# A slot-to-row table with per-tile gathers and scatters in two expert mixtures, and a respaced schedule in the second attention

## The chip, the cores and the metric

The kernel is one program on one core of a Trainium2 chip. Its metric is device time in microseconds for one execution. TensorE is called PE, VectorE DVE, ScalarE ACT, GpSimd POOL; SP is the queue of SyncE, which issues DMAs.

## What is computed

Two pre-norm layers over 2 x 1024 tokens of 256 channels, all in float32; each layer is an attention and a mixture of experts, both added to the stream X. The second attention is causal, with 16 query heads on 4 key groups from a latent of 64, rotary parts, and softmax. The mixture is where most of the change is:

```python
scores = jax.nn.softmax(t @ gate_w.T, axis=-1)          # 2048 tokens, 16 experts
weights, indices = jax.lax.top_k(scores, TOP_K)          # TOP_K = 2
y = jnp.zeros_like(t)
for e in range(N_EXPERTS):
    w_e = jnp.sum(jnp.where(indices == e, weights, 0.0), axis=-1)
    y = y + _swiglu(t, w1[e], w3[e], w2[e]) * w_e[:, None]
z = _swiglu(t, sw1, sw3, sw2)                            # shared expert, two halves
return (y + z).reshape(shape)
```

## The kernel before

Each engine has its own program, written out by hand in one function per engine block; semaphores tie them together. Stages follow one another: first attention, mixture of layer 0, second attention, mixture of layer 1.

**Mixture** (`experts` on PE, ACT, DVE and SP, `route` on POOL). X is normalised to XN (`layer_norm`, on DVE with a square root from ACT), transposed to XT on PE, and 16 logits per token are taken. The shared expert is 32 units, 16 token tiles by 2 halves. A unit or tile q is `up` (two products with 352 columns into bank b), `silu` on ACT, `hidden` on DVE, `turn_h` (transposes), `turned_h` on ACT, `down`, and then `shared_out` on DVE, which adds into X, or `tile_out`, which copies an expert tile's result to ys. PE goes ahead by q: up(q), turn_h(q-1), down(q-2). The first NSH = 28 units run while DVE works out the routing between them; then come NTILE = 48 tiles of 128 slots, each owned by one expert (its number is loaded into a register), and NTAIL = 4 shared units.

Routing gives each token two slots (`slot`). POOL scatters XN's rows to `slots` in DRAM, 32 indirect DMAs of 128 rows. SP then loads tile after tile from `slots` into xs, four tiles ahead, and stores ys to `outs`, two buffers. When all 48 tiles are stored, POOL gathers both results of each token tile back, 32 indirect DMAs into yg, and DVE adds them to X with the token's weight (two operations for each of 16 tiles). In layer 0 the next layer norm follows behind each fourth tile.

```python
sp.wait_ge(m["scattered"], 16 * 2 * NT)
for g in range(4):
    load(g, g)
```

**Second attention** (`attention1` on all engines). It runs through 4 groups of heads by 2 batches (n), and for each n two pairs (p) of 16 units or slots s. A unit is a 128-row block of queries for one head. `scores(s)` on PE, `row_max(s)` on DVE, `probs(s)` on ACT; some slots later `turned(u)` transposes its probabilities into banks 4 and 5, in groups of up to four tiles that ACT and DVE take in turn; `values` multiplies with the latents. Units from 8 on are wider than a bank: 5 to 8 tiles of keys, two groups each. Bank 7 (`psX`) serves everything else: Q and K chunks for the next pair or n (Qa, Qb, K), output rows O0 to O3, weights A and V. A chunk in it is read by ACT (`plain`), turned on DVE (`rotate`), summed on POOL (`summed`), then split into a high part (`high_part`, ACT) and a low part (`low_part`, POOL). Tables say what stands at which slot: `TURN_AT`, `VALUES_AT`, `VALUES_END`, `SUMS_AT`, `NORMED_AT` and `X1_AT`. Reciprocals of the row sums go to DRAM and back as a broadcast (`norm_rows` on SP): SP sends the rows, waits for them to land, and sends two broadcasts.

## Time and profile before

| what | us |
|---|---|
| median of 3 runs | 2004.12 (1996.85 to 2005.5) |
| profiled execution, its time | 2001.28 |
| its span, first to last instruction | 1999.4 |
| PE / DVE / ACT / POOL busy | 1710.6 / 1033.7 / 755.0 / 512.9 |
| second attention | 859 to 1697 |
| mixture of layer 0, of layer 1 | 559 to 858, 1697 to 1999 |

Busy time is that in which an engine executes; a DMA's issue is not in it, but POOL's indirect DMAs are, since POOL works on them. In a row, out<-in names what is written and read, L is the line of the kernel, x the count, and a bracket at the end is the idle time ahead, with what ended it. The granted clock is PE's share of its full speed (2.4 GHz).

### The profile page before, as it was taken

To read this page: it belongs to the slowest core of one execution; us is meant where nothing else is said; L and a number is where in the kernel's file an instruction comes from. 1 tells how busy PE (TensorE), PEld (TensorE's weight loads), DVE (VectorE), ACT (ScalarE), POOL (GpSimd) and SP (SyncE) were. 2 spreads that over 40 slices of the span, in tenths; PEclk is the share of its full clock that TensorE was granted. 3 is DMA by queue.
4 is the path that set the end of the run, shared out by engine and by line. 5 is a ranking of instruction groups with operands and counts; after the bars stand their busy time and mean duration, and the time that the engine had idled before them with its cause. 6 is when DMAs were issued, how large, how long until landed. Compare 5 with 4: busy or idle time off the path is not lost.

```text
span 1999.4 us, 30561 instructions
## 1 busy us (share of the span) xinstructions
PE 1710.6 (86%) x9200; PEld 1130.1 (57%) x9201; DVE 1033.7 (52%) x2013; ACT 755.0 (38%) x1646; POOL 512.9 (26%) x504
## 2 busy tenths in 40 slices
PE   4888888898879899568899989998999996889991
PEld 3544454454567566335666656665666675666660
DVE  6655655665355222645656565656565652542223
ACT  1034333344422222126454545554555552222220
POOL 2000000000005000654535443534354530060006
PEclk9699999999959899769999999999999998699995
DMA  4233321233362222400210021001100101622224
GB/s 126 55 90 85 91 63 44 69 84 90 127 196 71 80 89 87 143 3 9 34 17 12 12 36 17 12 12 36 17 12 12 34 12 14 196 85 78 90 81 129
DMA packets 114528, 127.39 MB, mean 64 GB/s; under 512 B 52908, under 2 KB 98092, under 8 KB 113420
## 3 DMA queue, kind: packets, MB, share of 16 engines
q1 hardware_dynamic: 108268, 109.12, 21.3%
q0 software_dynamic: 6144, 16.79, 2.6%
q8 instruction: 65, 1.06, 0.3%
q14 instruction: 51, 0.42, 0.1%
HBM read 62.54 MB, written 29.49 MB: 46 GB/s over the span
## 4 chain that ended last, share of the span: by engine, by line
PE 63%; DVE 13%; issue 8%; DMA 7%; POOL 6%; ACT 2%; SPq 1%; DVEq 0%; ACTq 0%; POOLq 0%
PE PS L1441 8%; PE PS L1587 8%; PE PS L1477 6%; PE PS L1612 5%; PE PS L1599 5%; PE PS L1542 4%; PE PS L1270 4%; DVE MXP L908 3%; POOL slots L556 3%; PE PS L1562 3%; PE PS L1306 3%; PE PS L1290 3%; PE PS L1351 2%; DMA rows<-rc 2%; PE PS L1330 1%
## 5 line engine op out<-in xcount | busy, mean ns | idle before, releaser
L1150 DVE TENSOR_REDUCE mneg<-PS 128x1 f32<-128x128 f32 (+7 forms) x256 | 193.3, 756 | 251.1 <-PE PS L1590 248.7
L659 ACT ACTIVATE PT<-PS 128x1024 f32<-128x1024 f32 (+1 forms) x192 | 153.7, 809 | 220.7 <-PE PS L1294 132.1
L770 ACT ACTIVATE P<-PS,mneg 128x128 f32<-128x128 f32 (+7 forms) x256 | 189.7, 741 | 100.8 <-DVE mneg L1150 98.5
L908 DVE TENSOR_REDUCE MXP<-PS 128x4 f32<-128x512 f32 x288 | 188.9, 687 | 41.5 <-PE PS L1272 40.0
L1599 PE MATMUL PS<-ident,P 128*128 128x128 f32 x1152 | 177.7, 280 | 36.7 <-DVE PT L1157 29.1
L1270 PE MATMUL PS<-KS,QS 128*128 128x512 f32 (+3 forms) x384 | 154.4, 457 | 29.7 <-DVE MXP L908 17.9
L778 ACT ACTIVATE PT<-PS 128x512 f32<-128x512 f32 (+1 forms) x192 | 104.3, 543 | 192.7 <-PE PS L1599 191.7
L1477 PE MATMUL PS<-W,hT 88*128 (+1 forms) x640 | 170.4, 389 | 3.6 <-ACT hT L718 1.8
L1587 PE MATMUL PS<-KH,QH 128*128 128x512 f32 (+3 forms) x384 | 158.2, 467 | 12.0 <-issue 8.6
L706 ACT ACTIVATE sg<-PS 128x176 f32<-128x176 f32 x160 | 50.8, 318 | 302.9 <-PE PS L1441 302.9
L1542 PE MATMUL PS<-XT,WQ 128*128 128x512 f32 x256 | 136.0, 657 | 32.9 <-ACT r L756 22.2
L1599 PEld LDWEIGHTS PS<-ident,P 128*128 128x128 f32 x1152 | 126.1, 143 | 54.0 <-DVE PT L1157 35.8
L583 POOL TENSOR_TENSOR F<-r,rope 128x512 f32<-128x512 f32 x80 | 117.1, 1464 | 151.2 <-ACT r L756 151.2
L1009 DVE TENSOR_TENSOR hb<-sg,PS 128x176 f32<-128x176 f32 x160 | 54.0, 338 | 188.5 <-PE PS L1464 130.3
L1441 PE MATMUL PS<-W,xTs 128*128 x384 | 139.7, 487 | 9.2 <-issue 9.0
L563 POOL DMA_INDIRECT yg<-outs,slot x64 | 61.6, 963 | 327.1 <-DMA outs<-ys 308.1
L1612 PE MATMUL PS<-PT,CA 128*64 128x256 f32 (+1 forms) x1280 | 142.7, 365 | 0.8 <-DVE PT L1157 0.8
L1290 PE MATMUL PS<-QS,KS 128*128 128x512 f32 (+2 forms) x384 | 119.4, 397 | 12.9 <-DMA QS<-mh 12.6
L586 POOL TENSOR_TENSOR F<-F,r 128x512 f32<-128x512 f32 x80 | 103.0, 1288 | 86.2 <-DVE r L1143 85.2
L556 POOL DMA_INDIRECT slots<-XN,slot x64 | 62.4, 975 | 238.7 <-DVE slot L1076 219.8
L1477 PEld LDWEIGHTS PS<-W,hT 88*128 88x128 f32 x640 | 109.8, 191 | 22.2 <-issue 12.6
L1270 PEld LDWEIGHTS PS<-KS,QS 128*128 128x128 f32 x384 | 78.8, 207 | 74.3 <-DVE MXP L908 59.5
(159 smaller groups left out, 3027.7 us busy)
## 6 DMA issues: line engine op xcount, KB each, us to landing
W<-in_w_dram SPq DMA_DIRECT2D x6, 2816.0 KB
QS<-QKs SPq DMA_DIRECT2D x128, 128.0 KB, 2.4
KS<-QKs SPq DMA_DIRECT2D x128, 128.0 KB, 2.4
xs<-slots SPq DMA_DIRECT2D x96, 128.0 KB, 2.0
outs<-ys SPq DMA_DIRECT2D x96, 128.0 KB, 1.7
NB<-rows SPq DMA_DIRECT2D x128, 64.0 KB, 3.5
slots<-zeros SPq DMA_DIRECT2D x1, 6144.0 KB, 20.4
wqn<-in_wqn_dram SPq DMA_DIRECT2D x5, 512.0 KB, 4.5
```

Source lines behind the costliest of these rows:

```text
L659: nc.scalar.activation(PT[:, s % 4, :, lo:QC], PS[:, 2 * (s % 2):2 * (s % 2) + 2, lo:QC], ACT.Exp, scale=0.25).then_inc(a0["probs"], 1)
L770: nc.scalar.activation(P1[:, s % 4, 0:unit_width(s)], scored, ACT.Exp, bias=mneg1[:, s % 4:s % 4 + 1], accum_out=sum1[:, j % 2, 2 * h + i: ...
L908: nc.vector.reduce_max(MXP[:, h, 4 * u:4 * u + 4], PS[:, 4 + i % 2, :].rearrange("p (b k) -> p b k", k=P), AXX).then_inc(a0["max_taken"], 1)
L1150: nc.vector.reduce_max(mneg1[:, s % 4:s % 4 + 1], scored, AXX, negate=True).then_inc(a1["maxed"], 1)
L1270: last = nc.tensor.matmul(out, QS[:, par, h, qt * P:(qt + 1) * P], KS[:, par, h, k0 * P:(k0 + blocks) * P], start=True, stop=not diag)
L1290: last = nc.tensor.matmul(PS[:, bank, wide(lo):QC], KS[:, par, h, kt * P:(kt + 1) * P], QS[:, par, h, qc * QC + wide(lo):(qc + 1) * QC], s ...
L1441: last = nc.tensor.matmul(PS[:, b, 0:2 * HID], x[kc], w[kc], start=(kc == 0), stop=(kc == 1))
L1477: last = nc.tensor.matmul(PS[:, 6 + b, 0:D], hT[:, b, half, :], w[half], start=(half == 0), stop=(half == 1))
L1542: last = nc.tensor.matmul(bank, WQ[:, heads + "ab".index(use[1]), kc, :], XT[:, kc, lo:lo + QC], start=(kc == 0), stop=(kc == 1))
L1587: nc.tensor.matmul(PS[:, bank, at:at + width], q[:, p, h, queries], k[:, b, k0:k0 + width], start=start, stop=(q is QL and bank != parts[- ...
L1599: last = nc.tensor.transpose(PS[:, 4 + t % 2, k * P:(k + 1) * P], P1[:, u % 4, (k0 + k) * P:(k0 + k + 1) * P], ident[:])
L1612: last = nc.tensor.matmul(psO[64 * h:64 * h + 64, lo:2 * P], CA[:, b * TB + kt, :], PT1[:, j % 2, h, kt, lo:2 * P], start=(kt == 0), stop= ...
```

## The change

**Mixture.** The slots are no longer filled by scatters. From its slot each token gets a tile g (`gf`) and a place in it (`rf`). DVE writes one-hot matrices, `oneR` for the place and, over 48 tiles, `Mv` with the token's number and its weight; on PE 2 x 16 products (`invert`) sum them to a table with, for each slot, the number of its token and the weight. From it come `src_row` (row 0 is zeros, for empty slots) and `dst_row` (empty slots go to rows behind the results). XN is stored whole in `xrows`; POOL gathers each tile's rows into xs and scatters each tile's results, weighted in `tile_out`, to their tokens' rows in `yrows`. ys has four buffers. When all are there, SP loads both results of a token tile with one plain DMA into yg (8 buffers), and DVE adds them. NTAIL goes from 4 to 12, so 20 shared units stand ahead of the tiles and 12 behind; `combine(i)` stands between them. On SP the results' loads now come ahead of the wait for the last `up` and of the attention's weights. SP's loop over tiles is gone and DVE's is written out. In `layer_norm` the root is three Newton steps on DVE.

**Second attention.** Every unit is turned three slots behind its scores (before: two from unit 8 on). Bank 7 is used at even slots only (`X1_AT`); high and low parts follow three slots behind, and ACT reads the new chunk ahead of that. The last `values` and what hangs on it come a slot later.

```diff
-    TURN_AT.setdefault(_u + (3 if _u < 8 else 2), []).append(_u)
+    TURN_AT.setdefault(_u + 3, []).append(_u)
-VALUES_AT = {8: (0, 0, 2), 12: (1, 0, 4), 16: (2, 0, 6), 19: (3, 0, 4), 21: (3, 4, 8)}
+VALUES_AT = {8: (0, 0, 2), 12: (1, 0, 4), 16: (2, 0, 6), 20: (3, 0, 4), 22: (3, 4, 8)}
...
-NORMED_AT = {11: 0, 14: 1, 18: 2, 23: 3}
-X1_AT = [{0: "O1", 2: "Qa0", 3: "Qb0", 5: "O2", 7: "Qa1", 8: "Qb1", 10: "O3", 13: "V"},
-         {0: "A", 1: "K0", 3: "Qa0", 4: "Qb0", 6: "K1", 8: "Qa1", 9: "Qb1", 14: "O0"}]
+NORMED_AT = {11: 0, 14: 1, 18: 2, 24: 3}
+X1_AT = [{0: "O1", 2: "Qa0", 4: "Qb0", 6: "O2", 8: "Qa1", 10: "O3", 12: "Qb1", 14: "V"},
+         {0: "A", 2: "K0", 4: "Qa0", 6: "Qb0", 8: "K1", 10: "Qa1", 12: "Qb1", 14: "O0"}]
...
-NTAIL = 4
+NTAIL = 12
...
+                sp.wait_ge(LN[1 + 2 * layer]["xn"], NT)
+                sp.dma_start(xrows[layer][1:1 + T, :].rearrange("(t p) d -> p t d", p=P), XN[:]).then_inc(m["xn_out"], 16)
+            def results(m, layer):
+                for b in range(4):
+                    sp.wait_ge(m[f"stored{b}"], 16 * NTILE // 4)
+                for i in range(NT):
+                    if i >= 8:
+                        sp.wait_ge(m["added"], 2 * (i - 7))
+                    rows = yrows[layer][0:2 * T, :].rearrange("(j t p) d -> t p j d", j=2, p=P)
+                    sp.dma_start(yg[:, i % 8], rows[i]).then_inc(got[i % 8], 16)
...
+            def route(m, layer):
+                def gather(g):
+                    nc.gpsimd.indirect_dma_start(xs[:, g % 4, :], None, xrows[layer], bass.IndirectOffsetOnAxis(src_row[:, g:g + 1], 0)).then_inc(m[f"xs{g % 4}"], 16)
+                def scatter(g):
+                    pool.wait_ge(m["y"], NSH + g + 1)
+                    nc.gpsimd.indirect_dma_start(yrows[layer], bass.IndirectOffsetOnAxis(dst_row[:, g:g + 1], 0), ys[:, g % 4, :], None).then_inc(m[f"stored{g % 4}"], 16)
+                pool.wait_ge(m["xn_out"], 16)
+                pool.wait_ge(m["ids"], 1)
+                for g in range(4):
+                    gather(g)
+                for g in range(NTILE):
+                    if g + 4 < NTILE:
+                        pool.wait_ge(m["t"], g + 1)
+                        gather(g + 4)
+                    if g >= 2:
+                        scatter(g - 2)
...
+                for _ in range(3):
+                    link(nc.vector.scalar_tensor_tensor(t, y, -0.5, y, ALU.mult, ALU.mult))
+                    link(nc.vector.tensor_tensor(t, t, var, ALU.mult))
+                    link(nc.vector.scalar_tensor_tensor(y, t, 1.5, y, ALU.add, ALU.mult))
...
+                dve.wait_ge(m["inv"], 1)
+                number = PS[:, 2, 0:NTILE]
+                link(ts(far[:, 0], number, T + 0.5, None, ALU.is_gt))
+                link(ts(far[:, 1], number, 0.0, None, ALU.is_equal))
+                link(tt(far[:, 1], far[:, 1], numbers[:, 2 * NT:], ALU.mult))
+                nc.vector.scalar_tensor_tensor(src_row[:], far[:, 0], -float(T), number, ALU.mult, ALU.add)
+                nc.vector.scalar_tensor_tensor(dst_row[:], number, -1.0, far[:, 1], ALU.add, ALU.add)
+                nc.vector.tensor_copy(wS[:], PS[:, 2, NTILE:2 * NTILE]).then_inc(m["ids"], 1)
...
+                def combine(i):
+                    dve.wait_ge(m["y"], (2 * i if 2 * i < NSH else 2 * i + NTILE) + 2)
+                    dve.wait_ge(got[i % 8], 16 * (NT // 8 * layer + i // 8 + 1))
+                    for j in range(2):
+                        if j:
+                            dve.wait_ge(m["added"], 2 * i + 1)
+                        tt(X[:, i, :], X[:, i, :], yg[:, i % 8, j, :], ALU.add).then_inc(m["added"], 1)
...
+                for q in range(NSH, STEPS + 2):
+                    if q < STEPS:
+                        hidden(q, q % 2)
+                    out(q - 2)
+                    for i in range(NT):
+                        behind = max(3 + i * (NTAIL - 2) // NT, 2 * i - NSH + 3)
+                        if q == NSH + NTILE + behind:
+                            combine(i)
...
+                def invert(j):
+                    pe.wait_ge(m["inv_in"], j + 1)
+                    for i in range(NT):
+                        last = nc.tensor.matmul(PS[:, 2, 0:2 * NTILE], oneR[:, j, i, :], Mv[:, j, i, :], start=(j == 0 and i == 0), stop=(j == 1 and i == NT - 1))
...
+                    if q in (COUNT_AT + 6, COUNT_AT + 7):
+                        invert(q - COUNT_AT - 6)
```

PE, second attention, second pair of a group: the rows from the chunk of slot 9 (L1542) on, before. L1587 and L1590 are a unit's scores and mask, L1599 transposes of probabilities.

```order
L1542 MATMUL PS<-XT,WQ 128x512 x2
L1582 REGISTER_ALU
L1587 MATMUL PS<-KH,QH 128x512
L1587 MATMUL PS<-KH,QH 128x256
L1587 MATMUL PS<-KL,QH 128x512
L1587 MATMUL PS<-KL,QH 128x256
L1587 MATMUL PS<-KH,QL 128x512
L1587 MATMUL PS<-KH,QL 128x256
L1590 MATMUL PS<-masks,identb 128x128
L1599 MATMUL PS<-ident,P_91 128x128 x4
L1597 REGISTER_ALU
L1599 MATMUL PS<-ident,P_91 128x128 x5
```

The same slot 10 in the change (L1620 scores, L1632 transposes, L1575 the chunk).

```order
L1632 MATMUL PS<-ident,P_91 128x128 x4
L1615 REGISTER_ALU
L1620 MATMUL PS<-KH,QH 128x512
L1620 MATMUL PS<-KH,QH 128x256
L1620 MATMUL PS<-KL,QH 128x512
L1620 MATMUL PS<-KL,QH 128x256
L1620 MATMUL PS<-KH,QL 128x512
L1620 MATMUL PS<-KH,QL 128x256
L1623 MATMUL PS<-masks,identb 128x128
L1632 MATMUL PS<-ident,P_91 128x128 x4
L1601 REGISTER_ALU
L1575 MATMUL PS<-XT,WQ 128x512 x2
```

Slot 9 has lost its chunk, slot 10 the transposes of unit 8 (x5), and has a chunk of its own.

DVE, mixture, routing: what stands ahead of hidden(10) (L1009) for j = 0, before.

```order
L1074 TENSOR_TENSOR R<-R 128x256
L1075 TENSOR_REDUCE rt<-R 128x16
L1076 CAST slot<-rt 128x16 uint32<-128x16
L1009 TENSOR_TENSOR hb<-sg,PS 128x176
L1016 TENSOR_TENSOR X<-X,PS 128x256
```

And in the change (hidden is L1022).

```order
L1087 TENSOR_TENSOR R<-R 128x256
L1088 TENSOR_REDUCE rt<-R 128x16
L1089 TENSOR_SCALAR gi<-rt 128x16
L1090 CAST gf<-gi 128x16
L1091 SCALAR_TENSOR_TENSOR rf<-gf,rt 128x16
L1092 TENSOR_TENSOR oneR<-rf,small 128x2048
L1094 TENSOR_TENSOR owner<-gf,small 128x768
L1095 TENSOR_TENSOR Mv<-owner,numbers 128x16x48
L1096 TENSOR_TENSOR Mv<-owner,rt 128x16x48
L1022 TENSOR_TENSOR hb<-sg,PS 128x176
L1029 TENSOR_TENSOR X<-X,PS 128x256
```

Four wide operations and three small ones stand where one cast did; the same piece follows for j = 1.

POOL, mixture of layer 0, the end of the first attention's loop and what follows, before and in the change.

```order
L540 COMPARE_AND_BRANCH
L556 DMA slots<-XN,slot 6144x256 x32
L563 DMA yg<-outs,slot 128x256 x32
L569 MEMSET r_89 128x1024
```

```order
L550 COMPARE_AND_BRANCH
L563 DMA xs<-xrows,src_row 128x256 x7
L567 DMA yrows<-ys,dst_row 10240x256
L563 DMA xs<-xrows,src_row 128x256
L567 DMA yrows<-ys,dst_row 10240x256
```

The two blocks of 32 have become 48 gathers and 48 scatters that alternate through the tiles.

## Rows read from the trace of the kernel before

**Rows 1.** Stage windows of the span, some of them

```profile
661.00:801.00 140.00, 134.00 (x576) 88.51 (x575) 36.59 (x96) 41.47 (x143) 0.00 (x0) 0.99 0.26 83
801.00:858.00 57.00, 29.58 (x95) 16.16 (x93) 36.02 (x115) 10.72 (x24) 32.07 (x33) 0.66 0.40 125
...
859.00:1697.00 838.00, 748.21 (x4492) 518.73 (x4492) 484.65 (x715) 415.04 (x933) 364.17 (x304) 0.95 0.11 18
...
1943.00:1999.40 56.40, 11.89 (x55) 8.75 (x53) 20.12 (x44) 3.19 (x11) 30.49 (x32) 0.62 0.39 121
```

**Rows 2.** What PE waited for from 967 to 1697 us: us, times, longest

```profile
PE PS L1599 <- DVE PT L1157: 27.0, 15, 9.0
PE PS L1542 <- ACT r L756: 14.7, 6, 2.5
PE PS L1542 <- DVE X L1178: 9.9, 14, 1.1
```

**Rows 3.** Timeline of PE, second attention, two waits

```profile
1223.47 0.33 PE L1599 MATMUL PS<-ident,P 128*128 128x128 f32 x1 [1.77 <-DVE PT L1157]
...
1267.69 1.98 PE L1542 MATMUL PS<-XT,WQ 128*128 128x512 f32 x4 [2.43 <-ACT r L756]
```

**Rows 4.** What PE waited for in the mixture of layer 0

```profile
PE PS L1455 <- DMA xs<-slots: 7.9, 1, 7.9
```

**Rows 5.** POOL's instructions by line: count, duration ns min/median/max; idle before them

```profile
L556 POOL DMA_INDIRECT slots<-XN,slot x64: 966/972/1162, 613.9 to 1796.2; - x64
...
L563 POOL DMA_INDIRECT yg<-outs,slot x64: 942/952/1137, 808.6 to 1990.3; - x64
...
  issue: 14.6, 48
...
L583 POOL TENSOR_TENSOR F<-r,rope x80: 1263/1288/1767, 870.0 to 1613.7; 128x512 f32<-128x512 f32 x80
```

**Rows 6.** What SP's queue waited for, whole span: us, times, longest

```profile
SPq L480 <- DMA rows<-rc: 521.6, 63, 10.3
...
SPq L477 <- DVE rc L1166: 211.5, 46, 94.6
```

**Rows 7.** Timeline of the mixture of layer 0, before and at the first tile

```profile
583.17 3.43 PE L1412 MATMUL PS<-gw,XT 128*128 128x16 f32 x16
...
612.87 0.33 DVE L1009 TENSOR_TENSOR hb<-sg,PS 128x176 f32<-128x176 f32 x1
...
615.51 0.95 DVE L1079 TENSOR_TENSOR owner<-tl,small 128x768 f32<-128x768 f32 x1
...
660.88 2.29 PE L1441 MATMUL PS<-W,xTs 128*128 x4
```

**Rows 8.** Timeline behind the tiles, layers 0 and 1

```profile
800.92 1.35 PE L1441 MATMUL PS<-W,XT 128*128 128x352 f32 x4
...
803.19 1.35 PE L1441 MATMUL PS<-W,XT 128*128 128x352 f32 x4
...
805.66 0.42 DVE L1090 COPY ys<-PS 128x256 f32<-128x256 f32 x1 [0.40 <-PE PS L1477]
...
843.61 0.17 DVE L866 TENSOR_SCALAR rs<-mv 128x4 f32<-128x4 f32 x1
...
845.13 1.39 DVE L876 TENSOR_SCALAR XN<-X,mv,rs 128x256 f32<-128x256 f32 x4
...
855.39 1.38 DVE L876 TENSOR_SCALAR XN<-X,mv,rs 128x256 f32<-128x256 f32 x4
...
1943.70 1.35 PE L1441 MATMUL PS<-W,XT 128*128 128x352 f32 x4
...
1993.02 1.00 DVE L1123 SCALAR_TENSOR_TENSOR X<-yg,rt,X 128x256 f32<-128x256 f32 x2 [1.39 <-DMA yg<-outs,slot]
```

**Rows 9.** DMA issues: count, median us from issue to landing

```profile
slots<-XN,slot POOLq DMA_INDIRECT x64, 2.4
...
yg<-outs,slot POOLq DMA_INDIRECT x64, 2.7
```

More of the change, by code:

```diff
@@ L192, in build @@
         ones = sb("ones", [P, P])
-        small = sb("small", [P, 16 + 256 + NTILE * 16])
+        small = sb("small", [P, SMALL])
+        numbers = sb("numbers", [P, 2 * NT + NTILE])
         zeros = sb("zeros", [P, D])
@@ L289, in build @@
         eid = pm("eid", [P, NTILE], I32)
-        slot = pm("slot", [P, 2, NT], U32)
-        slots = nc.dram_tensor("slots", [NTILE * P, D], F32, kind="Internal").ap()
-        outs = nc.dram_tensor("outs", [NTILE * P, D], F32, kind="Internal").ap()
+        rsi = sb("rsi", [P, 1, NT], I32)
+        gi = pm("gi", [P, 2, NT], I32)
+        gf = pm("gf", [P, 2, NT])
+        rf = pm("rf", [P, 2, NT])
+        far = pm("far", [P, 2, NTILE])
+        wS = pm("wS", [P, NTILE])
+        src_row = pm("src_row", [P, NTILE], U32)
+        dst_row = pm("dst_row", [P, NTILE], U32)
+        xrows = [nc.dram_tensor(f"xrows{n}", [1 + T, D], F32, kind="Internal").ap() for n in range(2)]
+        yrows = [nc.dram_tensor(f"yrows{n}", [2 * T + NTILE * P, D], F32, kind="Internal").ap() for n in range(2)]
         PS = ctx.enter_context(nc.psum_tensor("PS", [P, 8, QC], F32))
@@ L419, in _ @@
             sp.wait_ge(zero_made, 1)
-            sp.dma_start(slots.rearrange("(g p) d -> p g d", p=P), zeros[:, None, :].to_broadcast([P, NTILE, D])).then_inc(zero_in, 16)
+            for n in range(2):
+                sp.dma_start(xrows[n][0:1, :], zeros[0:1, :]).then_inc(zero_in, 16)
             def experts(m, layer):
@@ L506, in _ @@
             experts(moe[0], 0)
+            results(moe[0], 0)
             sp.wait_ge(moe[0]["u"], STEPS)
@@ L510, in _ @@
             experts(moe[1], 1)
+            results(moe[1], 1)
             for i in range(4):
@@ L606, in pair @@
                             normalise(n, p, NORMED_AT[s])
-                        before = turns.get(s - 2)
+                        before = turns.get(s - 3)
                         if before in CHUNKS[p]:
@@ L827, in attention1 @@
                 pair(7, 1, 1, 7)
-                for u in (14, 15):
+                for u in (13, 14, 15):
                     take_turned(7, 1, u)
@@ L1094, in experts @@
-                for q in range(NSH, NSH + 4):
-                    hidden(q, q % 2)
-                    if q < NSH + 2:
-                        shared_out(q - 2)
-                    else:
-                        tile_out(q - 2, q % 2)
-                with dve.Fori(0, NTILE // 2 - 2) as k:
-                    for j in range(2):
-                        q = NSH + 4 + 2 * k + j
-                        hidden(q, j)
-                        stored = 16 * k + 16
-                        tile_out(q - 2, j)
@@ L1127, in experts @@
                         layer_norm(next_norm, i // 4, 4)
+                for q in range(COUNT_AT + 8, NSH):
+                    shared(q)
+                for q in range(NSH, STEPS + 2):
[6 more added lines that the diff above has]
+                            combine(i)
             dve.wait_ge(a0["x_used"], x_index(8, "W1b", "end") + 1)
@@ L1690, in attention1 @@
                 pair(7, 1, 1, 7, 3)
-                for s in range(16, 22):
+                for s in range(16, 23):
                     for u in TURN_AT.get(s, ()):
```

144 lines of the change are left out of this document (58 added, 86 removed).

## The prediction

> **What bounds the kernel now.** First the stage windows [rows 1]; their columns are the stretch, its length, busy time and count of PE, PE's weight loads, DVE, ACT and POOL, then the granted clock, the DMA share and GB/s. The second attention (859 to 1697 us) is the largest stage: 838 us, PE busy 748, DVE 485, ACT 415, clock 0.95. PE bounds it, so each place where PE stands costs its length. The list of what PE waited for [rows 2] and two waits of the timeline [rows 3] show short waits that come back in every group of heads: in a group's second pair 2.43 us for ACT's read of bank 7, in its first pair 1.77 us for DVE's copy of transposes.
>
> Each mixture has three parts. Shared units run on PE, then PE stands 7.9 us for the first gathered tile [rows 4]. Then 48 tiles take 661 to 801 us, 140/48 = 2.91 us each, with PE busy 134 of 140 and POOL not at all [rows 1]. Then PE runs out (busy 29.6 of 57 us, in layer 1 11.9 of 56.4) while POOL gathers 32 results: 0.95 us for one indirect DMA and 14.6/48 = 0.30 of issue, so 1.27 with the scatters' 0.97 [rows 5]. That is 41 us per layer before the tiles, half of it beside shared units, and 41 behind them.
>
> **The sum is made against the profiled execution:** span 1999.4, time 2001.3 us; 2.8 under the median of the runs, 2004.1.
>
> **Second attention: bank 7 and transposes.** No matrix product is added or taken out. The waits for DVE's copies, ACT's read and DVE's add into X are 27.0 + 14.7 + 9.9 = 51.6 us [rows 2]. The longest, 9.0, stands in the very last pair, where few chunks run and SP's chain of reciprocal rows sets the pace; it stays. That leaves 42.6, some 6.4 per group of heads. The 1.77 goes: the double turn at slot 10 is gone, and turn(8) stands a slot later behind another unit's scores. The 2.43 goes: bank 7 now has a whole unit more to be read. The waits behind out rows (up to 1.1) are not all moved, but at slot 2 one more eight-tile transposition, about 1.0, now stands between O1 and Qa0. I take 38 of the 42.6, and 2 more for the like waits in the first pairs, ahead of 967 us. **Gain 40.** Bounds: 20, if half of the waits come back elsewhere, and 48.
>
> What is late next is SP's chain. For each of a group's eight reciprocals SP waits for the rows to land before it sends the broadcast: 521.6/63 = 8.3 us [rows 6]. With its own issues that is about 10 us, 80 of a group's 838/8 = 105. SP's idle time before a new reciprocal was 211.5 - 94.6 (the stay in a mixture) = 117 us, about 15 per group. A group gets 5 us shorter, so some 10 are left, and I cost the chain at nothing. If that cover goes, POOL's normalise stands, behind it POOL's low parts, and then ACT's high parts and exponentials.
>
> **Mixture, before the tiles (twice).** Removed are 32 scatters and the tile load behind them. Shared units ahead of the tiles fall from 28 to 20, 2.27 us each (800.92 to 803.19 [rows 8]). Added on DVE for each j: one operation over 2048 elements, three over 768, three small ones. 768 elements took 0.95 us [rows 7]; by that, 2048 is an estimate of 2.3 to 2.5. So 2.3 + 3 x 0.97 + 0.6 = 5.8 us, twice, and six small operations (1.3) behind the product. Added on PE: 2 x 16 float32 products of 96 columns, two instructions each. With 16 columns one took 3.43/16 = 0.214 us [rows 7], set by its weight load, so 64 x 0.215 = 13.8 us. DVE's blocks stand ahead of hidden(10) and hidden(11), for which PE waits. Hidden(10) started at 612.87 [rows 7]; now it starts at 618.6 and PE stands 5.7 us. The first inversion (6.9 us on PE) covers DVE's second block but for some tenths. Counted on so, PE ends the first inversion at 627.0 and the second at 636.2; the table is ready at 637.7; POOL's first four gathers start 1.27 apart and land 2.7 later, the last by 645.5. PE turns the first one at 651.5, behind seven units (15.9 us), so it finds it there. The first tile product starts at 652.5 where it was 660.88 [rows 7]: **-8.4**. The eight units left out are no gain, they come back at the end. The layer norm ahead has 12 chained small operations where it had six and a trip to ACT: 2.4 us against 1.5 (843.61 to 845.13 [rows 8]), +0.9. Together -7.5, twice: **-15**. Bounds: -20, and 0 if DVE's wide operations take twice as long.
>
> In the first attention's layer norm DVE waits for constants behind it, which hides the 0.9s; the constants are one small load more: +0.5.
>
> **The tiles.** PE's order is as before. POOL was idle here and now does a gather and a scatter per tile: 2 x 1.27 = 2.54 us against 2.91, a cover of 0.37. Behind scatter(g-2), which waits for y, stands gather(g+5), which PE wants more than two tiles later. Landing is 2.4 and 2.7 us [rows 9] against four buffers, 4 x 2.91 = 11.6. Cost 0; if the cover goes, PE waits for xs, and each 0.1 us costs 9.6 over 96 tiles. Bounds 0 and +56 (rival 2).
>
> **Behind the tiles, layer 0.** Count from T, the first shared product of the tail, 800.92 before. The last tile's y is written at T+5.2 (805.66 and 0.42 [rows 8]); its scatter lands 2.6 later, a plain load some 2.7 after that: first results at T+10.8. From there DVE bounds the stage: 32 adds (two took 1.00 [rows 8]; without the weight 0.96) 15.4 us, four layer norms of 5.65 (stage row to stage row 4.8, and the 0.9) 22.6, 18 operations of shared units 7.5; so 45.5, and T+56.3. Before, the last XN was written at 856.8, T+55.9. DVE takes POOL's place as the bound: **+0.4**. On SP the attention's first weights (wc, rope and six more) are moved behind the results' loads and the last shared unit's product, which DVE now holds back to T+38.7; it was T+8. They land at T+49, and PE's first latent waits for all of them; four latents and transposes follow it, partly beside DVE's last layer norm: **+3**. Bounds 0 and +9.
>
> **Behind the tiles, layer 1.** No layer norm stands in it: from T+10.8 15.4 us of adds and 7.4 of shared work, last add at T+33.6; I take T+35, since PE stood 3 us and its clock may fall. The output took 5.4 more (last add 1994.0 [rows 8] to 1999.4). So T+40.3 against 1999.4 - 1943.7 = 55.7: **-15.4**. Bounds -19 and -8.
>
> **Sum:** -40 - 15 + 0.5 + 0.4 + 3 - 15.4 = -66.5, and 2001.3 - 66.5 = **1935**.
>
> **Rivals.** 1. *The attention's waits only move.* SP's chain of rows becomes what a group waits for, or DVE's rotations in slots 11 and 13 delay the row maxima. For it: 80 us of SP in every group. Against: the 15 us of idle. 10 gained in place of 40: **1965**, 12%.
>
> 2. *POOL sets the pace of the tiles.* POOL's products over SBUF took 1.29 at the median and 1.77 beside DVE [rows 5]. By that ratio, 1.37, a pair takes 3.49, 0.58 over 2.91: +56 over 96 tiles; if half of the DMAs meet DVE, +28: **1963**, at most 1991. Against it: the slowest of 64 gathers took 1.14, 0.19 over the median. 11%.
>
> 3. *Slower.* The gather and the scatter of a tile follow one another to their landing, since descriptors aren't written while DVE holds the port: 2.4 + 2.7 = 5.1 us a tile [rows 9], 2.2 over: +211, **2146**. It decides from 66.5/96 = 0.69 over, 3.6 us a tile. Against it: 32 in a row went at 1.27 with that same landing, beside a DVE busy 36 of 57 us [rows 1]. 5%.
>
> The Trainium skill, "SBUF — State Buffer", its part on the three doors, speaks for the third: a DMA issued by GpSimd that takes 620 ns alone took about 3100 beside a DVE copy that holds the shared ports, and it advises SP's or ACT's queue. By that figure a pair is 6.2 us and the time about 2250. The slowest row here is 0.19 above its median, so for these operations the trace doesn't agree.
>
> **How the numbers follow.** Forecast 72%, rivals 12, 11 and 5. All of the forecast's terms at their best give 1915, and the attention at 20 gives 1955; reaching into rivals 1 and 2, the range is **1917 to 1968**. A measurement of this kernel tells 0.5%, 10 us, from no change. Faster: the forecast, rival 1 and nearly all of rival 2, 0.94; the same, the rest of it, 0.02; slower, rival 3 beyond its point, 0.04.
>
> **What would show it.** PE's waits for DVE's copies, ACT's read and DVE's add sum to under 10 us outside the tail, and the stage takes 795 to 800 us. No wait of PE for xs; first tile product 66 us behind the first shared one, 74.4 before; 2.9 us a tile. POOL busy about 1.9 us per tile. Layer 1 ends 40 us behind its last tile product. One late wait for weights ahead of the first latent. Wrong: 3.1 us a tile and more with PE waiting for xs is rival 2; a stage above 820 us, rival 1; PE standing over 8 us at units 10 to 13, DVE's table dearer than taken.

## The result: 50 us faster than forecast

| | us |
|---|---|
| before, median beside the change | 2003.92 (1996.85 to 2005.5) |
| changed kernel, median | 1884.57 (1882.54 to 1886.65) |
| ratio | 0.9411, 95% interval 0.9386 to 0.9436 |
| forecast | 1935 (1917 to 1968) |
| profiled span, before and after | 1999.4, 1880.5 |

The change is faster, as forecast, by 119 us where 66.5 were in the sum, and the time lies below the range. Stage windows of the changed kernel, with the columns of [rows 1]: the tiles of layer 0, the tail behind them, the second attention up to its last output product, and the end behind the last tile of layer 1.

```profile
652.44:779.49 127.05, 124.39 (x576) 88.01 (x575) 39.21 (x96) 41.46 (x143) 86.50 (x89) 1.00 0.31 91
779.49:844.35 64.86, 47.48 (x180) 30.05 (x178) 42.42 (x155) 14.26 (x36) 3.86 (x4) 0.89 0.36 113
...
844.35:1625.10 780.75, 728.17 (x4489) 508.45 (x4489) 462.84 (x715) 411.79 (x932) 360.41 (x304) 0.97 0.13 19
...
1845.08:1880.50 35.42, 29.75 (x131) 21.34 (x129) 22.17 (x59) 7.76 (x25) 2.91 (x3) 0.97 0.60 193
```

Cut at the same events in both kernels (first shared product, first tile product, first shared product behind the tiles, called T as in the prediction), the 118.9 us of span come from:

| stretch | before | after | difference | in the sum |
|---|---|---|---|---|
| up to layer 0's first shared product | 586.45 | 590.51 | +4.1 | +1.4 |
| shared units ahead of the tiles, both layers | 149.3 | 123.3 | -26.0 | -16.8 |
| 2 x 48 tiles | 280.3 | 254.5 | -25.8 | 0 |
| T to layer 1's first shared product | 927.7 | 876.8 | -50.9 | -35.7 |
| T of layer 1 to the end | 55.7 | 35.4 | -20.3 | -15.4 |

(The sum's two 0.9 of layer norm are put where they fall.) What PE waited for in the second attention now, from 947 to 1620 us, to be set against [rows 2]:

```profile
PE PS L1620 <- issue: 10.2, 2, 5.5
PE PS L1632 <- DVE PT L1180: 5.2, 5, 1.6
PE PS L1595 <- POOL oN L614: 4.9, 4, 1.4
PE PS L1620 <- ACT P L784: 3.5, 6, 1.2
```

DVE's copies keep 5.2 of 27.0 us, ACT's read of bank 7 and DVE's add into X are gone from the list. The same stage before, also up to the last output product, had PE busy for 744.75 of 834.67 us at clock 0.96:

```profile
862.46:1697.13 834.67, 744.75 (x4490) 518.15 (x4489) 484.65 (x715) 415.04 (x933) 364.17 (x304) 0.96 0.11 18
```

PE's idle time fell from 89.9 to 52.6 us, 37.3 less; its busy time fell by 16.6 more, with as many records. Without the wait ahead of the last product, for POOL's normalised rows (5.7 us before, 7.8 now), the granted clock was 0.96 and is 0.98, and 744.75 x 0.96/0.98 is 729.6: the clock can stand for nearly all of the 16.6.

The mixture of layer 0 in the changed kernel's timeline: DVE's table, PE's stand, both inversions, the table's end, POOL's first gathers and the first tile product.

```profile
617.37 2.29 DVE L1092 TENSOR_TENSOR oneR<-rf,small 128x2048 f32<-128x2048 f32 x1
...
619.58 0.95 DVE L1094 TENSOR_TENSOR owner<-gf,small 128x768 f32<-128x768 f32 x1
...
622.82 0.65 PE L1495 MATMUL PS<-ident,hb 128*88 128x128 f32 x2 [4.82 <-DVE hb L1022]
...
624.97 5.66 PE L1454 MATMUL PS<-Mv,oneR 128*128 128x96 f32 x32
...
632.76 3.71 PE L1454 MATMUL PS<-Mv,oneR 128*128 128x96 f32 x32
...
637.47 0.20 DVE L1113 COPY wS<-PS 128x48 f32<-128x48 f32 x1
...
638.57 1.14 POOL L563 DMA_INDIRECT xs<-xrows,src_row  x1 [180.72 <-DVE wS L1113]
...
652.44 1.35 PE L1472 MATMUL PS<-W,xTs 128*128 x4
```

PE stands 4.8 us for hidden(10) (5.7 forecast), and the second inversion takes 3.71 us (6.9 forecast). POOL's operations by line, to be set against [rows 5]:

```profile
L563 POOL DMA_INDIRECT xs<-xrows,src_row x96: 940/971/1142, 638.6 to 1834.9; - x96
```

```profile
L567 POOL DMA_INDIRECT yrows<-ys,dst_row x96: 970/989/1001, 660.9 to 1850.6; - x96
```

Neither is much longer beside DVE's work than in [rows 5] (0.95 and 0.97), and PE never waits for xs in the tiles.

### The profile page after: what moved, and what is told of

It reads as the page before. It is cut to its first block, busy times and chain, and to the rows that moved or that the text cites. A ratio compares the mean times of both kernels' runs of the same rounds, so it can differ in the third digit from the quotient of the medians.

```text
span 1880.5 us, 30102 instructions
## 1 busy us (share of the span) xinstructions
PE 1688.7 (90%) x9328; PEld 1135.1 (60%) x9329; DVE 1044.9 (56%) x2121; ACT 743.2 (40%) x1628; POOL 573.1 (30%) x568
## 3 DMA queue, kind: packets, MB, share of 16 engines
q1 hardware_dynamic: 87440, 90.34, 20.3%
## 4 chain that ended last, share of the span: by engine, by line
PE 64%; DVE 11%; DMA 11%; issue 7%; POOL 3%; SPq 2%; ACT 1%; DVEq 0%; POOLq 0%; ACTq 0%
PE PS L1472 10%; PE PS L1508 7%; DMA rows<-rc 7%; PE PS L1620 6%; PE PS L1645 5%; PE PS L1632 4%; PE PS L1575 4%; PE PS L1293 4%; DVE MXP L921 3%; PE PS L1329 3%; PE PS L1313 3%; PE PS L1595 3%; PE PS L1374 2%; PE PS L1495 2%; PE PS L1353 2%
## 5 line engine op out<-in xcount | busy, mean ns | idle before, releaser
L1632 PE MATMUL PS<-ident,P 128*128 128x128 f32 x1152 | 179.5, 280 | 14.3 <-ACT P L784 7.0
L563 POOL DMA_INDIRECT xs<-xrows,src_row x96 | 93.2, 971 | 309.3 <-DVE wS L1113 259.4
L1620 PE MATMUL PS<-KH,QH 128*128 128x512 f32 (+3 forms) x384 | 155.0, 458 | 20.6 <-issue 10.2
L1632 PEld LDWEIGHTS PS<-ident,P 128*128 128x128 f32 x1152 | 124.5, 142 | 31.1 <-issue 11.3
L1472 PE MATMUL PS<-W,xTs 128*128 x384 | 135.1, 474 | 5.7 <-issue 5.7
L599 POOL TENSOR_TENSOR F<-r,rope 128x512 f32<-128x512 f32 x80 | 110.9, 1386 | 87.6 <-ACT r L770 85.7
L1022 DVE TENSOR_TENSOR hb<-sg,PS 128x176 f32<-128x176 f32 x160 | 53.9, 337 | 150.3 <-ACT sg L720 88.0
L545 POOL COPY VS<-V 128x64 f32 (+1 forms) x64 | 12.7, 251 | 408.6 <-PE PS L1329 382.6
L1313 PE MATMUL PS<-QS,KS 128*128 128x512 f32 (+2 forms) x384 | 119.9, 399 | 13.0 <-DMA QS<-mh 12.8
L1575 PE MATMUL PS<-XT,WQ 128*128 128x512 f32 x256 | 129.3, 629 | 2.5 <-ACT r L770 2.5
```

Of the source, the lines that this page charges most:

```text
L1313: last = nc.tensor.matmul(PS[:, bank, wide(lo):QC], KS[:, par, h, kt * P:(kt + 1) * P], QS[:, par, h, qc * QC + wide(lo):(qc + 1) * QC], s ...
L1472: last = nc.tensor.matmul(PS[:, b, 0:2 * HID], x[kc], w[kc], start=(kc == 0), stop=(kc == 1))
L1575: last = nc.tensor.matmul(bank, WQ[:, heads + "ab".index(use[1]), kc, :], XT[:, kc, lo:lo + QC], start=(kc == 0), stop=(kc == 1))
L1620: nc.tensor.matmul(PS[:, bank, at:at + width], q[:, p, h, queries], k[:, b, k0:k0 + width], start=start, stop=(q is QL and bank != parts[- ...
L1632: last = nc.tensor.transpose(PS[:, 4 + t % 2, k * P:(k + 1) * P], P1[:, u % 4, (k0 + k) * P:(k0 + k + 1) * P], ident[:])
```

## Experiments

The runs were made on five chips, each beside the kernel before, whose median was 2022 us for the two halves and for `dve_written_out` and `sp_written_out`; 2008 for `change_again`, `rows_not_sent`, `plain_traffic` and `both_written_out`; 2038 for `four_buffers`, `multiplied_out`, `copied_out` and `one_expert`; 2012 for `rows_by_pool`, `plain_transfers`, `register_moved` and `pe_padded`; and 2004 for `four_reciprocals` and `turns_alone`. "Pace" is the time from the first tile product to T over 48, in layers 0 and 1: 2.917 and 2.922 us before, 2.647 and 2.656 after.

### The two halves

`attention_alone` is the kernel before with only the tables and rules of the second attention; `mixture_alone` is the changed kernel with those taken back.

```diff
-                        before = turns.get(s - 2)
+                        before = turns.get(s - 3)
```

> The kernel before with the change's second attention alone (tables, parts three slots behind, last values a slot later). Theory 'the two halves add': the stage from the attention's first row to the first shared product of layer 1 was 866.3 us before and 811.7 after both, 54.6 less, so 2004 - 54 = 1950 us, and the stage at 812 to 816. Rival 'the mixture feeds the attention' (a part of the 54.6 comes from the clock or from the later weights, my forecast of 40 was right for the tables): stage at 825 to 828, total about 1964.

> The changed kernel with the old schedule of the second attention. Theory 'the two halves add': 1884.6 + 54.6 = 1939 us, with both tile loops still at 2.65 us per tile. Rival 'the mixture feeds the attention': the attention's old schedule takes 852 us or less in place of 866, total 1925 or less.

Measured: 0.9832 (0.9787 to 0.9877) and 0.9687 (0.965 to 0.9724), so for the attention neither expectation came out. The product, 0.9524, is short of the changed kernel's 0.9411. The stretch from T to layer 1's first shared product was 920.4 us with the attention alone, 957.2 with the mixture alone, and 950.3 in `dve_written_out`, which has the old form of both here; the attention gave 30 us. The rows of reciprocals took longer to land on this chip. SP's waits in attention_alone, from 960 us to the stage's end:

```profile
SPq L480 <- DMA rows<-rc: 563.9, 60, 11.1
SPq L477 <- DVE rc L1166: 25.1, 8, 8.3
```

563.9/60 = 9.4 us for a landing, 8.3 in [rows 6], and SP has 25 us left in the whole stage, where it had 117 by [rows 6]. So the changed kernel was run again on another chip:

> The changed kernel itself, once more beside the kernel before on the chip of this call. On the chip of the first call the kernel before took 2022 us where the prediction's took 2004, and all of the 18 more lay in the second attention, where the rows of reciprocals took 9.2 us to land (8.3 there). Theory 'the halves add': the ratio is the product of the two parts alone, 0.9832 x 0.9687 = 0.9524 on a chip with such slow landings, and 0.941 on one with 8.3. Rival 'the halves help one another': 0.941 on either.

Measured: 0.9395 (0.9341 to 0.9449), at landings of 8.7 us. That fits the theory and the rival alike. The other runs decide between them, since each chip has kernels with the old and with the new schedule of the second attention. Here is SP's mean wait for a landing, and behind it the stretch from T to layer 1's first shared product:

| chip | old schedule, us | new schedule, us |
|---|---|---|
| of the result | 8.3: 927.7 | 8.4: 876.8 |
| of change_again | 8.4: 937.9 | 8.5 and 8.7: 876.9, 885.8 |
| of plain_transfers | 8.9: 938.8, 945.0 | 9.1: 886.1 |
| of the two halves | 9.2 to 9.4: 950.3, 946.7, 957.2 | 9.4: 920.4 |
| of copied_out | 9.7 to 9.9: 964.3, 969.2, 971.0 | 10.0: 945.4 |

Each is one profiled execution, and some 7 us of a stretch hang on the mixture that goes with it. The old schedule loses slowly as the landings get longer, the new one fast from 9.1 us on, and the gain falls from 50 to 60 us to 20 to 30. On the last chip `copied_out`, the changed kernel but for one copy in place of a multiplication, took 1949 us where the kernel before took 2038, 0.956 by single runs. The rival had 0.941 on either kind of chip; it falls.

### SP's chain of reciprocals

`rows_not_sent` takes the chain out of the changed kernel; the second attention's outputs then lack their division.

```diff
-                    sp.dma_start(rows1[at].rearrange("h (i q) -> q (h i)", q=P), rc1[:, at, :], allow_slow_non_contiguous=True).then_inc(a1[f"row{at}"], 16)
-                    sp.wait_ge(a1[f"row{at}"], 32 * m + 16 * (j // 2 + 1))
```

> The changed kernel without SP's chain in the second attention: the reciprocals' rows are not sent to DRAM and not waited for, and both broadcasts read a constant row, so the second attention's outputs are not divided by their sums. Theory 'the chain paces the attention' (a group needs 8 x (landing + about 2) us of SP, close to or above its length): the attention becomes 10 us shorter at least, and 40 or more shorter where the rows take 9.3 us to land; PE's waits for POOL's normalised rows and low parts go. Rival 'the chain has slack': under 5 us of change against the changed kernel on the same chip.

Measured: 0.9221 (0.9183 to 0.9259), 1850.1 us where the changed kernel had 1890.8 on the same chip. From T to layer 1 it is 841.4 against 885.8 us. From the same chunk in the first group of heads to the last output product, first in the changed kernel on that chip and then without the chain:

```profile
958.13:1639.31 681.18, 645.43 (x4038) 457.08 (x4036) 399.00 (x631) 362.07 (x820) 298.87 (x258) 0.98 0.16 19
```

```profile
948.06:1593.37 645.31, 636.43 (x4038) 451.65 (x4036) 394.78 (x631) 362.29 (x820) 295.12 (x258) 1.00 0.07 20
```

The chain costs the changed kernel some 40 us. Of the 35.9 in this stretch 26.9 are PE's waits and 9.0 its slower products, at clock 0.98 in place of 1.00. How does it reach PE? DVE's waits in the changed kernel on that chip:

```profile
DVE rc L1189 <- POOL oN L614: 21.8, 14, 4.7
```

DVE takes a reciprocal only when POOL has used the one two back, and behind it stand row maxima and PT copies. `four_reciprocals` gives reciprocals, rows and broadcasts four buffers:

```diff
-                    if not (isinstance(m, int) and m == 0 and j < 2):
-                        dve.wait_ge(a1["normed"], 4 * m + j - 1)
-                    nc.vector.reciprocal(rc1[:, j % 2, :], sum1[:, j % 2, :]).then_inc(a1["recip"], 1)
+                    if not (isinstance(m, int) and m == 0):
+                        dve.wait_ge(a1["normed"], 4 * m + j - 3)
+                    nc.vector.reciprocal(rc1[:, j, :], sum1[:, j % 2, :]).then_inc(a1["recip"], 1)
```

> The changed kernel with four buffers in place of two for reciprocals, their rows in DRAM and their broadcasts, so that DVE's reciprocal waits for POOL's product four back, not two. Nothing else moves. Theory 'the chain reaches PE through DVE's queue': DVE's wait for POOL's products (21.8 us in 14 places of the changed kernel) goes, row maxima and transposes' copies behind it come in time, and the attention takes 10 to 20 us less; ratio to before 0.930 to 0.935, where the changed kernel has 0.940. Rival 'PE waits for the normalised rows themselves': under 3 us of gain, ratio 0.939 to 0.942.

Measured: 0.9347 (0.9318 to 0.9376), 1872.6 us, with landings of 8.8 us. That wait of DVE is gone, and T to layer 1 takes 872.4 us, against 885.8 and 876.8 in the two profiles of the changed kernel. Of the versions that leave nothing out it is the fastest. Its interval lies below the changed kernel's first one (0.9386 to 0.9436) and overlaps with the second (0.9341 to 0.9449), and the three were measured on three chips. So the gain over it, 0.5 to 0.7%, is likely and not established. PE's waits, to layer 1's layer norm, show what is left: the normalised rows themselves, for which the rival spoke, with 12.7 us in the changed kernel too.

```profile
PE PS L1596 <- POOL oN L615: 13.8, 4, 6.4
PE PS L1621 <- issue: 10.7, 2, 7.7
```

`rows_by_pool` moves the broadcasts, and the wait for the rows, from SP to POOL, three slots behind the reciprocal.

```diff
-                    sp.wait_ge(a1[f"row{at}"], 32 * m + 16 * (j // 2 + 1))
+                    pool.wait_ge(a1[f"row{at}"], 32 * m + 16 * (j // 2 + 1))
...
+                        pool.dma_start(NB1[64 * h:64 * h + 64, at, :], rows1[at, h:h + 1, :].to_broadcast([64, 2 * P])).then_inc(a1[f"nb{at}"], 16)
```

> The changed kernel with SP only sending the reciprocals' rows; POOL waits for them to land and sends the two broadcasts, three slots behind the reciprocal (an own small product carries its wait). Theory 'SP's serial wait paces the attention': SP no longer stands 8.5 us per reciprocal, the attention takes 20 to 40 us less than in the changed kernel, ratio to before 0.92 to 0.93. Rival 'POOL pays for it': two broadcasts cost POOL 2.5 us per reciprocal, its low parts come late, and PE waits for them: no gain or a loss, ratio 0.94 and more.

Measured: 0.9553 (0.9529 to 0.9577), slower than the changed kernel, as the rival said. POOL's waits:

```profile
POOL zeros L612 <- DMA rows<-rc: 96.8, 28, 6.5
POOL oN L621 <- DMA NB<-rows: 85.8, 29, 10.7
```

It stands 3.5 us at each of 28 landings (the small product there carries the wait), its low parts behind it, and PE waits 25.5 us for DVE's copies again.

### Transposes or bank 7

`turns_alone` is the kernel before with TURN_AT and the last values moved, nothing at bank 7.

```diff
-    TURN_AT.setdefault(_u + (3 if _u < 8 else 2), []).append(_u)
+    TURN_AT.setdefault(_u + 3, []).append(_u)
```

> The kernel before with only the transposes three slots behind everywhere (and the last values a slot later); bank 7's slots, high and low parts as before. By the waits that the prediction counted, 27.0 us for DVE's copies against 14.7 for ACT's read of bank 7 and 9.9 for DVE's add into X, the transposes alone give about 18 us, and 24.6 us of waits at bank 7 stay: ratio about 0.991. Rival 'bank 7 is what mattered': PE's waits for DVE's copies stay too, since DVE's rotations sit ahead of them, and the gain is under 8 us, ratio 0.996 or more.

Measured: 0.9846 (0.9815 to 0.9877), 29 us by the medians and 31 by the ratio, more than the 18 expected. The profiled execution was the slowest of its four and shows 22 us less from T to layer 1 than the kernel before on the result's chip. PE's waits from 930 us on:

```profile
PE PS L1542 <- ACT r L756: 17.7, 14, 2.5
...
PE PS L1599 <- DVE PT L1157: 8.8, 9, 3.8
```

The wait for DVE's copies falls from 27.0 to 8.8 us, ACT's read of bank 7 keeps its own (18.5 before, from the same 930 us on), and the waits for DVE's add into X are gone, though bank 7's table is the old one. Both waits were for the same engine; that fewer turns in a slot served both is my reading. In the changed kernel ACT's read is gone too, so bank 7's spacing takes that away. What it is worth alone wasn't run: `attention_alone`, with both, had 0.9832 on a chip with longer landings, and nothing here shows that the spacing added to the gain of the turns.

### The pace of the tiles

PE's program in the tiles is the same before and after. Eleven kernels asked why it goes faster. In `dve_written_out`, `sp_written_out` and `both_written_out` the kernel before loses its hardware loops.

```diff
-                with sp.Fori(0, NTILE // 4 - 1) as k:
+                for k in range(NTILE // 4 - 1):
```

> The kernel before with DVE's loop over 44 of the 48 tiles written out instead of a hardware loop of two tiles. The tiles went from 2.915 to 2.647 us each with PE's program the same. Theory A, the branch and register waits in DVE's loop delay hidden and tile_out and so PE: a tile takes 2.65 to 2.70 here, two mixtures give 24 us, total about 1980. Theory B, it is SP's loop or its plain DMAs: no change, 2.91 a tile, total 2004. Theory C, PE's own place in its instruction memory: a chance change, since DVE's program moves nothing of PE's, so 2.91 too.

> The kernel before with SP's loop over the tiles' loads and stores written out, DMAs the same. Theory B1, SP's branches and register work hold the semaphores or the loads up: 2.65 to 2.70 us a tile, total about 1980. Theory B2, the plain DMAs themselves (12672 packets in 140 us on the hardware queue, where the changed kernel has 4254 on POOL's queue) slow PE's register loads and fetches: no change, 2.91, total 2004. Theory A (DVE's loop): no change either.

> The kernel before with both SP's and DVE's tile loops written out. Theory D, the loops' branches on two queues add up: 2.65 to 2.70 us a tile, total 25 us under before. Theory B2, the plain transfers keep the rest: 2.80, as with SP's loop alone written out, total 10 to 11 under before.

> The changed kernel with, beside each of 44 tiles, one plain load of 128 KB and one plain store of 128 KB from SP's queue, written out without a loop, into a buffer and a DRAM tensor that nothing reads: the traffic that the kernel before had on that queue, on top of the change's own. Writing SP's loop out in the kernel before brought the tile from 2.91 to 2.80 us, writing DVE's out nothing; 0.15 down to 2.65 is left. Theory B2, plain transfers and their issue slow PE's register loads of the expert number: the tile goes from 2.65 to 2.80. Theory D, it is DVE's loop beside SP's written-out one: 2.65 to 2.68 here.

The last adds to the changed kernel SP's transfers of 44 tiles into yg and a spare tensor.

| kernel | pace, us |
|---|---|
| dve_written_out | 2.902, 2.915 |
| sp_written_out | 2.788, 2.822 |
| both_written_out | 2.793, 2.832 |
| plain_traffic | 2.663, 2.683 |

SP's loop is worth 0.11, DVE's nothing, 11 MB more of traffic 0.02. By ratio: 1.0006 (0.9984 to 1.0029), 0.9951 (0.9928 to 0.9974), 0.9928 (0.9907 to 0.995), and 0.9416 (0.9371 to 0.946). 0.15 is left, and neither theory B2 nor theory D explains it.

Then properties that differ, each by itself (single runs, read by their pace), and PE's register loads:

> The kernel before with both loops written out (2.79 and 2.83 us a tile) and four buffers ys in place of two, as the change has. Theory E, DVE's wait for a store two tiles back delays y and so PE's down: 2.65 to 2.68 us a tile. Rival: the stores had landed long before (1.7 us against two tiles), no change, 2.8.

> The kernel before with SP's loop written out (2.79 and 2.82 us a tile) and tile_out as a multiplication by 1.0 in place of a copy, as the change has one by a weight. Theory F, DVE's copy keeps PE's register load of the expert number waiting at SBUF: 2.65 to 2.68 a tile. Rival: no change, 2.8.

> The changed kernel with a copy in place of the multiplication in tile_out, so that the experts' results are left without their weights. Theory F: 2.75 to 2.9 us a tile. Rival: 2.65 as in the changed kernel.

> The kernel before with expert 0's weights for every tile, so without PE's four register loads per pair of tiles; the rest of the loops as they were. If the lost time stands at the register loads, a tile takes 2.49 us as in the units without them, 0.43 less than 2.92, and the total is about 40 us under before. If it stands at PE's branch, one tile in four keeps 0.5 to 1 us and the mean is 2.6 to 2.7.

```diff
-                    return pe.value_load(at, min_val=0, max_val=15)
+                    return 0
```

Measured: 2.823 and 2.901, 2.807 and 2.830, 2.648 and 2.660; none of the three brings the pace down. The 2.901, 0.07 over `both_written_out`, stays unexplained. With one expert: 2.556 and 2.569, between the two forecasts. The second and third tiles, ahead of PE's loop, take 2.49, before and after, and the first one too in the changed kernel:

```profile
1717.61 1.35 PE L1472 MATMUL PS<-W,xTs 128*128 x4
...
1720.10 1.35 PE L1472 MATMUL PS<-W,xTs 128*128 x4
```

So of the 0.43 us that a tile has over that, 0.36 go with the two register loads. They are not the cost by themselves: the tiles ahead of the loop have register loads too (at a fixed place, where the loop works it out), and their xs were loaded ahead. Nor is the cost even. By place in PE's loop of four, a tile of layer 1 took 2.73, 2.60, 3.10 and 3.33 us before, 2.66, 2.58, 2.57 and 2.95 in the changed kernel, and 2.66, 2.49, 2.48 and 2.63 with one expert; the fourth has the loop's branch. Two more pieces lie outside the loop: the first tile took 3.43 and 3.88 us in the two layers before, and 2.49 in the changed kernel; the last but one, in layer 1, 3.40 before, and 2.49 in the changed kernel and with one expert. The profile of one_expert also has a wait that the kernel before hardly shows, 0.9 us there:

```profile
PEld PS L1455 <- DMA xs<-slots: 9.9, 30, 0.6
```

With tiles of 2.56 us PE catches up with the loads of xs.

> The changed kernel with SP loading xs and storing ys with plain DMAs, written out, in place of POOL's 48 gathers and 48 scatters per mixture (so the experts get tokens in the wrong order and the results go to wrong rows). Theory G, what transfers the tiles use decides PE's pace (POOL's queue 2.65, SP's 2.80): 2.78 to 2.83 us a tile. Rival H, something else of the change does: 2.65 to 2.69.

> The kernel before with both loops written out (2.79 and 2.83) and all of the routing's tiles, the expert numbers among them, 22.5 KB higher in SBUF, where the changed kernel has them. Rival H1, the place of the numbers in SBUF sets how long PE's register load takes: 2.65 to 2.69 us a tile. Else 2.8.

> The kernel before with both loops written out and 2 x 16 products of 96 columns on PE ahead of the tiles, into a bank that nothing reads then, so that PE's loop lies 64 or more instructions later in its program. Rival H2, the place of PE's loop in its program sets the pace: a tile takes something other than 2.79 and 2.83 us, by 0.05 or more. Else 2.8.

```diff
+                for g in range(NTILE):
+                    if g + 4 < NTILE:
+                        sp.wait_ge(m["t"], g + 1)
+                        load(g + 4)
+                    store(g)
```

Measured: plain_transfers (SP in POOL's place, above) 2.811 and 2.794, register_moved 2.787 and 2.900, pe_padded 2.808 and 2.804. Theory G holds, H1 and H2 fall: how xs and ys are carried sets the pace, and other plain traffic beside it does not. plain_transfers changes two things at once, the queue with its kind of DMA and the order in which loads and stores stand on it. The code and the rows say what sets them apart. In the kernel before, and in plain_transfers, SP's order is load(g+4), store(g), load(g+5): a load stands behind the store of a tile whose result comes with the product three tiles on, so it is issued one tile ahead of its use. Timeline of the kernel before, SP's queue and PE's weight loads:

```profile
1862.64 0.89 PEld L1441 LDWEIGHTS PS<-W,xTs 128*128 128x128 f32 x4 [0.85 <-issue]
...
1862.82 0.35 SPq L444 DMA_DIRECT2D outs<-ys  x1
...
1863.43 0.34 SPq L437 DMA_DIRECT2D xs<-slots  x1
...
1865.32 0.89 PEld L1441 LDWEIGHTS PS<-W,xTs 128*128 128x128 f32 x4 [0.33 <-issue]
...
1866.31 0.14 PEld L1455 LDWEIGHTS PS<-ident,xs 128*128 128x128 f32 x1
```

A load lands 2.0 us behind its issue at the median:

```profile
xs<-slots SPq DMA_DIRECT2D x96, 128.0 KB, 2.0
```

So the one issued at 1863.43 lands at about 1865.4; its transposition is at 1866.31. PE doesn't stand for it, but it comes only behind the start of the product ahead of it. POOL's order in the change is gather(g+4), scatter(g-2): behind the scatter of the same tile stands a gather for two tiles later, by the order 5.3 us more of lead. In the traces of layer 1 the median from a load's issue to its transposition is 2.85 us before, 3.1 in sp_written_out, both_written_out and plain_transfers, and 7.2 to 7.3 in the changed kernel and plain_traffic. The products of four tiles in the changed kernel:

```profile
1751.99 0.89 PEld L1472 LDWEIGHTS PS<-W,xTs 128*128 128x128 f32 x4 [0.30 <-issue]
...
1754.60 0.89 PEld L1472 LDWEIGHTS PS<-W,xTs 128*128 128x128 f32 x4 [0.25 <-issue]
...
1757.06 0.91 PEld L1472 LDWEIGHTS PS<-W,xTs 128*128 128x128 f32 x4
...
1760.16 0.30 PEld L1472 LDWEIGHTS PS<-W,xTs 128*128 128x128 f32 x2 [0.73 <-issue]
```

The idle time that the profile calls issue, ahead of PE's weight loads in layer 1's tiles, before and then in the changed kernel:

```profile
PEld PS L1441 <- issue: 19.0, 45, 0.9
...
PEld PS L1477 <- issue: 6.4, 17, 0.9
```

```profile
PEld PS L1472 <- issue: 12.5, 31, 0.9
```

Ahead of the tiles' first products it fell from 19.0 to 12.5 us, ahead of the second ones from 6.4 to nothing: 12.9 us, where layer 1's tiles took 12.8 less. My reading: PE's queue reads ahead of its array and so hides a register load; a semaphore for xs that comes late holds the queue, and the loads behind it are bared. It fits the paces above, but for the two of 2.90: SP's loop delayed each load (0.54 to 0.61 us from store to load with it, 0.37 without), traffic elsewhere delays none of xs, and four ys buffers move no load. Neither half is dear alone: the changed kernel has the register loads and early xs at 2.65, one_expert late xs and no register loads at 2.56. It is argued, not shown: no kernel was run in which only SP's order is lagged, so the kind of DMA stays as a rival.

## Why the prediction missed

**Second attention, forecast -40.** The mechanism was right and the term that was counted came out near: idle time fell by 37.3 us, and the turns carried more of it and bank 7's spacing less than [rows 2] suggested. Left out was PE's busy time, 16.6 us: where PE stopped less it was granted more of its clock (0.96 to 0.98 up to the last wait here, and 0.98 to 1.00 without the chain). The sum priced waits alone, though [rows 1] had the clock at 0.95 in this stage and 0.99 in the tiles. **The chain "at nothing"** was wrong as a statement about slack: SP does have idle time left (50.3 us for a new reciprocal from 947 to 1624), but that is no slack for one reciprocal, whose way from DVE to POOL passes an 8.4 us landing with two buffers. Without the chain 40 us go. The kernel before was not run without its chain, so what the chain took from the gain isn't known; where landings took 8.3 to 8.4 us the forecast of 40 came out near all the same, which is luck in part. Rival 1 took hold in part where they took 9.4 us and more, and the attention gave 30.

**The tiles, forecast 0.** This is the step that failed most: 25.8 us. "PE's order is as before" was right and no reason. PE's idle time in [rows 1] was 6 us in 140, and I took it for a part of the work. Most of the cost did not even show as idle: in layer 0, 9.6 of the 13.0 us that went were booked as PE's busy time (134.00 to 124.39). But a tile took 2.92 us where the same instructions take 2.49 in tiles ahead of PE's loop. The difference was a cost with a cause, and I didn't ask for it. The sum bounded the stage at 0 to +56, with no gain in it; a bound of -0.43 x 96 = -41 could have been read from the trace. What the runs showed in its place: the pace hangs on how xs and ys are carried, 2.65 us with POOL's gathers and scatters and 2.80 with SP's loads and stores in the same kernel, and on SP's loop, some 0.11; why, is argued above and stays open.

**Rivals 2 and 3** fall: the gather takes 0.97 us at the median beside DVE, the scatter 0.99, and POOL is 86.5 us busy of 127. The slowest of these 192 took 1.14 us. The figure of the Trainium skill, "SBUF — State Buffer", for a DMA issued by GpSimd beside a DVE copy (620 ns to about 3100) is not tested by that. By another section of that page of the Trainium skill, "Who interferes with whom", a DVE instruction with at most one SBUF input, outside the two-port modes, does not contend with GpSimd. DVE's two operations per tile, hb<-sg,PS and ys<-PS,wS, both read a bank (PS) and have at most one full input in SBUF. The trace agrees with that (0.97 and 0.99 us at the median beside them); the prediction let the copy's figure speak for rival 3, and took the trace to disagree, where the figure did not apply.

**Ahead of the tiles, forecast -16.8, measured -26.0.** Of the 4.1 and 5.1 more per layer, 3.2 is the second inversion: 3.71 us for 32 instructions, 0.116 each, at clock 1.00. I priced them by [rows 7], 0.214 each, and that row stood in a stretch at clock 0.50 (1.2 GHz). The two stretches, before and then in the changed kernel:

```profile
583.00:587.00 4.00, 4.00 (x19) 3.93 (x18) 0.35 (x1) 1.88 (x2) 0.00 (x0) 0.50 0.70 143
```

```profile
632.70:636.30 3.60, 3.60 (x34) 3.58 (x33) 0.70 (x3) 0.00 (x0) 0.00 (x0) 1.00 0.00 0
```

The first inversion, behind a stand of 4.8 us, took 5.66, in part at that level. The table was ready at 637.7 (forecast 637.7), and the first tile product came at 652.44 (652.5), but that is luck: the stage began 4 us late, and the inversions, dearer in the sum than on the chip, made up for it.

**The front, forecast +1.4, measured +4.1.** I took the time behind the layer norm for a wait on constants. It is the length of an operation as the profile shows it, the same in both, and it moves with what is ahead of it. Before and after:

```profile
24.37 8.79 DVE L848 TENSOR_TENSOR coef<-coef,bqk 128x4 f32<-128x4 f32 x1
```

```profile
27.77 8.80 DVE L862 TENSOR_TENSOR coef<-coef,bqk 128x4 f32<-128x4 f32 x1
```

Four groups of Newton steps, 0.85 each, are the 3.4 us between the two rows.

**Behind the tiles.** Layer 0 was right: T to the attention's first product 64.9 us, 61.5 before, +3.4 forecast; the first results were added at T + 10.9 (forecast 10.8), and the one wait for late weights is there:

```profile
PE PS L1563 <- DMA wvT<-in_wvT_dram: 2.2, 1, 2.2
```

Layer 1 gave 20.3 for 15.4. The last add ended at 1877.1, T + 32.0, where the sum took 35, and the output took 3.4 for 5.4:

```profile
1876.22 0.88 DVE L1136 TENSOR_TENSOR X<-X,yg 128x256 f32<-128x256 f32 x2
1877.13 0.37 SPq L524 DMA_DIRECT2D out_dram<-X  x1
```

## What to carry to other kernels

Compare the time of a repeated step with what the bounding engine needs for the same instructions elsewhere in the trace: what is over is a cost, even where no wait is named, and a change that moves a neighbour's queue can free it. Look at the order on the queue that loads: a load that stands behind a store gets the store's lateness, and more lead in that order may be worth more than a buffer (argued here, not shown). Compare stretches that end at the same event on both sides. When waits on PE are priced, look at the granted clock of the stage as well, and take an instruction's duration from a row at the clock level at which it will run.

## What was unexpected of the hardware

SP waited 8.3 to 10.0 us at the mean for the landing of 512 values of 4 bytes (rows<-rc; 641.9/64 in copied_out, on the slowest chip), depending on the chip, while the kernel before took 2004 to 2038 us; the changed kernel's pace in the tiles of layer 0 was 2.647 us on either chip that it ran on. PE's register loads cost 0.18 us each at the mean in the kernel before (2.92 less 2.56, over two) and at most 0.08 in the changed one (2.65 less 2.49), with the same program, and nothing that shows in the first three tiles of the changed kernel (2.49 each). An addition over 4 columns on DVE (coef) is shown with 8.8 us.
